# A shorter softplus, another order at the opening, and the second channel half's state sums on VectorE

## What was changed

Softplus: before, ScalarE made seven operations for each channel half and VectorE four: `relu(x+b)`, `log(1+t)` with `t = exp(-|x+b|)`, replaced where `t` is small by `t` times a line times a quadratic. Now the bias is an extra row of the `dt` product, ScalarE makes five operations and VectorE three, and the polynomial of `t` replaces `max(x,0)+log(1+t)` where `x` is under `-log 32`. Opening: the first pair's gate stands ahead of its softplus in banks of its own, the second pair's taps stand ahead of the first transposes, the wait for the last normalised block moves from ahead of the first decays to behind them, and the second half's decays and the next pair's products are slotted one tile earlier or spread otherwise. State sums: chunks 2 and 3 of the second half go from TensorE to VectorE. Two waits of GpSimd on softplus steps go.

```diff
-PE_FROM = (0, 2)
-VECTOR_TILES = [k for k in range(UN) if k // ET >= HC or k // ET < PE_FROM[k % ET]]
+VECTOR_TILES = [k for k in range(UN) if k // ET >= HC or k % ET]
...
-                        act.activation(delta[:, et, :], bank, ACT.Relu, bias=bias)
-                        act.wait_ge(s_at, step(act.activation(bank, bank, ACT.Abs, bias=bias)))
-                        act.wait_ge(s_at, step(act.activation(bank, bank, ACT.Exp, scale=-1.0)))
...
-                        act.activation(lin, bank, ACT.Identity, scale=-LINE_A, bias=1.0)
-                        act.activation(quadratic, bank, ACT.Square, scale=QUAD_S, bias=sq_bias[:, 0:1]).then_inc(s_fac, 1)
...
-                        act.activation(log, bank, ACT.Ln, bias=1.0)
-                        act.activation(mask, bank, ACT.Relu, scale=-1.0, bias=small[:, 0:1]).then_inc(s_lm, 1)
+                        act.wait_ge(s_at, step(act.activation(t, bank, ACT.Abs)))
+                        act.wait_ge(s_at, step(act.activation(t, t, ACT.Exp, scale=-1.0)))
+                        act.activation(mask, bank, ACT.Relu, scale=-1.0, bias=small_x[:, 0:1])
+                        act.activation(log, t, ACT.Ln, bias=1.0).then_inc(s_lm, 1)
+
+                    def log1p_square(i, et):
+                        t, _, _ = log1p_buffers(i, et)
+                        act.wait_ge(s_pos, i * ET + et + 1)
+                        act.activation(front[et], t, ACT.Square, scale=QUAD_S, bias=sq_bias[:, 0:1]).then_inc(s_fac, 1)
...
                     for et in range(ET):
-                        softplus(0, et)
+                        gate_sigmoid(0, et)
+                    for et in range(ET):
+                        softplus_parts(0, et)
+                    for et in range(ET):
+                        log1p_square(0, et)
                     last_rstd()
-                    for et in range(ET):
-                        gate_sigmoid(0, et)
-                    act.wait_ge(s_a, NB)
                     decays(0, 0, 0, NS)
...
-                            if more and k == 7 + (i == 0):
-                                pool.wait_ge(s_r, n * ET + ET)
-                            if more and k == 8 + (i == 0):
-                                pool.wait_ge(s_delta, n * ET + ET)
                             times_c(i, c, et)
...
-                        dve.scalar_tensor_tensor(lin, quadratic, QUAD_C, lin, ALU.add, ALU.mult).then_inc(s_r, 1)
...
-                        dve.tensor_tensor(lin, lin, front[et], ALU.mult).then_inc(s_sd, 1)
-                        dve.wait_ge(s_sd, n + 1)
-                        dve.copy_predicated(log, mask.bitcast(mybir.dt.uint32), lin).then_inc(s_sd, 1)
...
-                        dve.tensor_tensor(delta[:, et, :], delta[:, et, :], log, ALU.add).then_inc(s_delta, 1)
+                        dve.scalar_tensor_tensor(delta[:, et, :], front[et], 0.0, log, ALU.max, ALU.add).then_inc(s_pos, 1)
...
+                        dve.scalar_tensor_tensor(front[et], front[et], QUAD_C, t, ALU.add, ALU.mult).then_inc(s_small, 1)
+                        dve.wait_ge(s_small, i * ET + et + 1)
+                        dve.copy_predicated(delta[:, et, :], mask.bitcast(mybir.dt.uint32), front[et]).then_inc(s_delta, 1)
...
+                    inner_taps(1, 0, 0, KC)
+                    inner_taps(1, 1, 0, KC)
                     transposes(0, 0)
 
-                    summed = {9: (0, 8), 10: (8, 10), 11: (10, 18)}
-                    summed_late = {0: (18, 25), 1: (25, 32)}
+                    summed = {9: (0, 5), 10: (5, 7), 11: (7, 12)}
+                    summed_late = {1: (12, 16)}
```

More of the change, by code:

```diff
@@ L1 @@
+import math
 from contextlib import ExitStack
@@ L34 @@
 EPS = 1e-5
[L35 to L39, removed]
+SMALL_X = -math.log(32.0)
+QUAD_S = 0.5674090461450807
+QUAD_B = -0.44048299952109804
+QUAD_C = 0.8059744998688574
 CBR = 3
 HR = 3
-PE_FROM = (0, 2)
-VECTOR_TILES = [k for k in range(UN) if k // ET >= HC or k // ET < PE_FROM[k % ET]]
+VECTOR_TILES = [k for k in range(UN) if k // ET >= HC or k % ET]
 XW = 32 + 2 * NS
-PACK_IN = [("in_z", EI), ("xp", ET * XW), ("conv_b", ET), ("dt_b", ET), ("a_log", ET * NS), ("dt_w", EI)]
+PACK_IN = [("in_z", EI), ("xp", ET * XW), ("conv_b", ET), ("a_log", ET * NS), ("dt_w", EI)]
 PACK_OUT = [("out_w", ET * D), ("dp", ET)]
@@ L772, in build @@
             bank_y = ps[:, 5, :]
-            ps_y = [ps[:, 5, et * HL:(et + 1) * HL] for et in range(ET)]
+            ps_y = ps[:, 5, 0:HL]
             front = (ps[:, 6, :], ps[:, 7, :])
@@ L779, in build @@
             sq_bias = sb("sq_bias", [128, 1])
-            small = sb("small", [128, 1])
+            small_x = sb("small_x", [128, 1])
             ncb = sb("neg_conv_b", [128, NL, ET])
@@ L787, in build @@
             h = [sb(f"h{k}", [128, NS, CH]) for k in range(HR)]
-            hcp = [sb(f"hc_for_pe{et}", [128, HC - PE_FROM[et], NS, CH]) for et in range(ET)]
+            hcp = sb("hc_for_pe", [128, HC, NS, CH])
             hcd = [sb(f"hc_for_vector{k}", [128, CH, NS]) for k in range(2)]
@@ L800, in build, with gate_bank, gate_sig, dt_c_bank @@
             bt, dtc = sh.bt, sh.dtc
-            dtr, csb, zeros = dtc[0:R, :], dtc[32:32 + NS, :], dtc[CH:CH + NS, 0:EI]
-            gate_sig_of = (quad, sg[0])
+            dtr, dtr_one, csb, zeros = dtc[0:R, :], dtc[0:R + 1, :], dtc[32:32 + NS, :], dtc[CH:CH + NS, 0:EI]
+            def gate_bank(i, et):
+                return front[et] if i else ps[:, et, :]
+            def gate_sig(i, et):
+                return (quad, sg[0])[et] if i else sz[0][:, et, :]
+            def dt_c_bank(i):
+                return front[0] if i else ps[:, 2, :]
             def log1p_buffers(i, et):
                 if et == 0:
-                    return line[:, :], quad[:, :], sg[0][:, :], sg[1][:, :]
-                return sz[i % 2][:, 0, :], sz[i % 2][:, 1, :], u[i % 2][:, 0, :], u[i % 2][:, 1, :]
+                    return line[:, :], sg[1][:, :], sg[0][:, :]
+                p = i % 2 if i else 1
+                return sz[p][:, 0, :], sz[p][:, 1, :], u[i % 2][:, 1, :]
             def vector_turn(i, k):
@@ L830, in build @@
             s_dtp = sem("m_dt_product_ready")
-            s_fac = sem("m_log1p_factors_ready")
             s_lm = sem("m_log_and_mask_ready")
-            s_r = sem("m_log1p_factors_used")
-            s_sd = sem("m_softplus_step")
+            s_pos = sem("m_softplus_of_large_ready")
+            s_fac = sem("m_log1p_square_ready")
+            s_small = sem("m_softplus_of_small_ready")
             s_delta = sem("m_delta_ready")
@@ L932, in inner_taps @@
                             pe.wait_ge(s_xr, i + 1)
-                            if i:
+                            if i > 1:
                                 pe.wait_ge(s_sz, (i - 1) * ET + et + 1)
+                            elif i:
+                                pe.wait_ge(s_delta, et + 1)
                         for k in range(first, last):
@@ L943, in dt_c_product @@
                             pe.wait_ge(s_xb, i * ET + et + 1)
-                            mm = pe.matmul(front[0][0:32 + NS, :], wi(i, "xp", et * XW, 32 + NS), xb[i % 3][:, et, :],
+                            if i == 0 and et:
+                                gate_product(0, 0)
+                            mm = pe.matmul(dt_c_bank(i)[0:32 + NS, :], wi(i, "xp", et * XW, 32 + NS), xb[i % 3][:, et, :],
                                            start=(et == 0), stop=(et == ET - 1))
@@ L958, in dt_product @@
                     def dt_product(i, et):
-                        pe.wait_ge(s_xpc, i * 3 + 2)
+                        if i == 0:
+                            pe.wait_ge(s_init, 7)
+                        pe.wait_ge(s_xpc, i * 3 + (2 if i else 1))
                         if et == 1 and i and i + 1 < PAIRS:
                             pe.wait_ge(s_xr, i + 2)
-                        pe.matmul(front[et], wi(i, "dt_w", et * 128, 128, R), dtr, start=True, stop=True).then_inc(s_dtp, 1)
+                        pe.matmul(front[et], wi(i, "dt_w", et * 128, 128, R + 1), dtr_one, start=True, stop=True).then_inc(s_dtp, 1)
                     def gate_product(i, et):
-                        pe.wait_ge(s_sd, (i * ET + et) * 2 + 1)
-                        pe.matmul(front[et], wi(i, "in_z", et * 128, 128), xr[i % 2], start=True, stop=True).then_inc(s_z, 1)
+                        if i:
+                            pe.wait_ge(s_delta, i * ET + et + 1)
+                        pe.matmul(gate_bank(i, et), wi(i, "in_z", et * 128, 128), xr[i % 2], start=True, stop=True).then_inc(s_z, 1)
                     def transposes(i, c):
@@ L988, in v_product @@
                             pe.wait_ge(s_scan, un - 1)
+                        if un == 0:
+                            pe.wait_ge(s_sz, ET)
                         if un == 1:
                             pe.wait_ge(s_a, NB)
+                            pe.wait_ge(s_xpc, 2)
                         for b in range(2):
@@ L996, in sum_states @@
```

(135 more changed lines are left out.)

11 lines of the change are left out of this document (removed).

## What the kernel has to compute

```python
xb, z = split(x @ in_w.T)                      # 256 channels each
xb = silu(conv(xb, cw) + cb)
delta, Bm, Cm = split(xb @ xp_w.T)
delta = softplus(delta @ dtw.T + dtb)
dA = exp(delta[..., None] * -exp(a_log))       # 16 states a channel
mi = delta[..., None] * Bm[:, :, None, :] * xb[..., None]
v = 0.6 * v + mi_t                             # for each of 512 steps
h = dA_t * h + v
y_t = einsum('ben,bn->be', h, C_t)             # sum over the states
y = (ys + dp * xb) * silu(z)
x = x + y @ out_w.T
```

## Baseline

| what | value |
|---|---|
| time, median of 3 (lowest to highest) | 1056.47 us (1046.7 to 1056.98) |
| profiled execution, its span | 1044.76 us, 1042.9 us |
| TensorE, VectorE busy | 982.2 us (94%), 757.0 us (73%) |
| ScalarE, GpSimd busy | 723.0 us (69%), 660.6 us (63%) |
| mean granted clock of TensorE | 0.92 of full |
| first scan of the first pair | 261.22 us from the start |

### One profiled run, no edit

One profiled execution on the slowest core, in us unless ns is written; L12 is line 12 of the kernel. 1 busy time (PEld: TensorE's weight loads), 2 busy tenths in 40 slices (PEclk: granted clock), 3 DMA queues, 4 the chain that ended last, 5 costly groups with the idle time before them and its releaser, 6 DMA issues. The chain is left out here.

```text
span 1042.9 us, 11520 instructions
## 1 busy us (share of the span) xinstructions
PE 982.2 (94%) x3344; PEld 564.9 (54%) x3344; DVE 757.0 (73%) x1001; ACT 723.0 (69%) x1409; POOL 660.6 (63%) x566
## 2 busy tenths in 40 slices
PE   7999999976899999999999999999989789999998
PEld 3447878742345445454454553544445344588886
DVE  5625556543578999999999999999986956244545
ACT  5458988848766776957868769677450235699996
POOL 0163445511566899898988988989988504444443
PEclk9999999995769989989899899999787889999999
DMA  6220313001111111112112121111124111202030
GB/s 208 82 79 3 107 63 102 1 27 62 40 42 41 61 62 61 63 61 71 51 62 76 53 75 63 61 61 63 61 97 137 49 58 64 81 1 92 2 102 11
DMA packets 28126, 66.63 MB, mean 64 GB/s; under 512 B 4928, under 2 KB 5184, under 8 KB 27936
## 3 DMA queue, kind: packets, MB, share of 16 engines
q1 hardware_dynamic: 28064, 65.90, 18.6%
HBM read 63.39 MB, written 2.49 MB: 63 GB/s over the span
## 5 line engine op out<-in xcount | busy, mean ns | idle before, releaser
L1492 DVE TENSOR_TENSOR_SCAN h<-decay,ps_m 128x1024 f32<-128x1024 f32 x128 | 292.6, 2286 | 23.2 <-PE ps_m L992 15.6
L992 PE MATMUL ps_m<-g,su 80*128 80x512 f32 x512 | 271.3, 656 | 27.8 <-POOL g L1283 12.6
L574 POOL TENSOR_TENSOR hidden_low_f<-hidden_f,hidden_high_f 128x512 fp32r<-128x512 f32 x96 | 124.0, 1292 | 162.0 <-ACT hidden_f L523 162.0
L1181 ACT ACTIVATE decay<-w,aneg 128x256 f32<-128x256 f32 x512 | 212.1, 495 | 11.8 <-DVE w L1397 10.9
L1312 POOL TENSOR_TENSOR hc_for_vector<-h,cb 128x1024 f32<-128x1024 f32 x80 | 191.3, 2391 | 37.7 <-DVE sz L1423 11.4
L992 PEld LDWEIGHTS ps_m<-g,su 80*128 80x128 f32 x512 | 99.9, 207 | 154.2 <-issue 135.9
L1283 POOL TENSOR_TENSOR g<-xn 64x512 f32<-64x512 f32 x128 | 143.9, 1125 | 35.3 <-DVE xn L1451 32.0
L696 DVE TENSOR_TENSOR hidden_low_f<-ps_f,hidden_high_f 128x512 fp32r<-128x512 f32 x96 | 66.4, 692 | 123.0 <-ACT ps_f L520 117.5
L1312 POOL TENSOR_TENSOR hc_for_pe<-h,cb 128x1024 f32<-128x1024 f32 x48 | 115.2, 2401 | 10.4 <-DVE sz L1423 5.4
L1192 ACT ACTIVATE su<-ps_m 64x256 f32<-64x256 f32 x64 | 23.9, 374 | 133.7 <-PE ps_m L975 64.8
L568 POOL TENSOR_TENSOR w_low_f<-w,w_high_f 128x512 fp32r<-128x512 f32 x32 | 39.5, 1298 | 94.5 <-DVE gates_f L661 94.5
(11 more groups left out here) (203 smaller groups left out, 1676.9 us busy)
## 6 DMA issues: line engine op xcount, KB each, us to landing
cb<-c_scratch SPq DMA_DIRECT2D x64, 512.0 KB, 3.6
gates_spread_f<-g_scratch SPq DMA_DIRECT2D x64, 256.0 KB, 4.6
w<-in_w SPq DMA_DIRECT2D x32, 256.0 KB, 5.6
x_res<-in_x SPq DMA_DIRECT2D x4, 256.0 KB, 3.5
x_scratch<-x_res SPq DMA_DIRECT2D x4, 256.0 KB, 4.5
w<-in_conv_w SPq DMA_DIRECT2D x1, 1024.0 KB, 8.7
out_x<-a SPq DMA_DIRECT2D x4, 256.0 KB, 4.3
w<-in_w_in SPq DMA_DIRECT2D x1, 676.0 KB, 9.5
```

The source lines that it names most:

```text
L574: pool.tensor_tensor(hl[:, q % RING, :], hf[:, q % RING, :], hh[:, q % RING, :].bitcast(F32), ALU.subtract)\
L992: mm = pe.matmul(ps[:, 2 * et + b, :], su[c % 2][:, et * 128:(et + 1) * 128], g[c % 2][:, b * NS // 2:(b + 1) * NS // 2, :], start=True, s ...
L1181: act.activation(decay[:, half, et, :, n, :], delta[:, et, half * HL:(half + 1) * HL].rearrange("p (c t) -> p c t", t=CH), ACT.Exp, scale= ...
L1492: dve.tensor_tensor_scan(h[un % HR][:, :, :].rearrange("p n t -> p (n t)"), decay[:, half, et, ch, :, :].rearrange("p n t -> p (n t)"), ps ...
```

## Measured

The kernel now needs 3.2% less time.

The changed kernel takes 1019.7 us in the median (1017.37 to 1039.22) against 1053.97 us: a ratio of 0.9677, 95% interval 0.9608 to 0.9747. Its profiled execution took 1017.37 us with a span of 1015.6 us, 27.3 us under the span of before. Executions of one kernel differ, mostly by 1 to 3%; the ratios leave out those more than 1.5% above the fastest, and the profiled execution of before was one of its faster ones (1044.76 us), so the traces show some 7 us less than the medians.

The account below looks back on a forecast made before the run. The prediction took VectorE to bound the pairs, with its net work as the price. Its terms, -9 us in seven pairs, -6 us in the opening and -2 us at the end, made -17 us: 1039 us, range 1025 to 1052.

Parts of the forecast that it names:

- -6 us for the opening: Before the first scan: gate operations move into ScalarE's idle time, four softplus operations go; -6 us counted.
- The step that the prediction worked out: In the opening, on ScalarE: the first decays should start 6 us sooner.
- VectorE bounds the pairs, so its net work is the price: In the pairs: VectorE never rests, 65.10 of 67 us, and part of TensorE's work can be deferred.
- VectorE's own term: VectorE's work per pair: two more reductions +2.4 us, shorter softplus -3.2 us, net -0.8 us.
- Seven pairs at -1.3 us: All pairs: VectorE's net -0.8 us each, plus gains from lost GpSimd waits and freer TensorE; -9 us together.
- The rival that was named: Less busy TensorE, lower clock longer, scans held up: pairs lose 2 us each, about 1068 us; slower by over 1%: 0.12.
- the -2 us for the end: At the kernel's end: the shorter last sums save 2 us.

## Looking back

### Why the prediction was wrong

It forecast 1039 us (1025 to 1052), as -9 us in the pairs, -6 us in the opening and -2 us at the end, and the time is 1019.7 us. The direction was right; the sum held the wrong terms.

**The main cause of the gain is the opening's new order.** With the old order alone put back the kernel took 1047.8 us, 0.9946 of before, and its second pair started at 347.03 us, where that of the kernel before started at 346.99 us and that of the changed kernel at 330.02 us. The shorter softplus and the moved sums are in that kernel, so these 17.0 us are the order's, at least on top of the new softplus; with the old softplus it was not tried.

**"-6 us for the opening" was the mis-sized term: 17.0 us.** The step that the prediction worked out was right: the first decays start at 244.63 for 250.12 us, 5.5 us sooner, where 6 were forecast (ScalarE's work there wasn't quite without a gap: it waited 1.40 us for TensorE ahead of 248.29 us). The first scan kept 3.7 us of it, since its product now stands behind the second pair's taps, the convolution's products; with the taps put back into the loop it came 5.5 us sooner than before. The prediction stopped at the first scan and took the first pair as one like the others, though it took 85.8 us where a middle pair took 68.4 us. That excess was there to be seen: in the first pair of before VectorE was busy for 63.2 us of 85.8 us, and its waits named TensorE. The changed order shortens that pair by 13.3 us. With the taps alone put back between the first tiles, VectorE waits 6.09 us for the second tile's product and the second pair starts 6.0 us later; with the later slots of the next pair's products and the old spread of the decays put back the first pair takes 5.5 us more. Only a part is the clock: with the old order and 16 extra matmuls, which bring TensorE's granted clock to 1.00 from 243 to 276 us, the second pair starts 4.5 us sooner and 12.5 us are still missing; the first pair then takes 80.6 us at a mean clock of 0.83, where the changed kernel's takes 72.5 us at 0.84.

**"VectorE bounds the pairs, so its net work is the price" is the step that failed.** With the shorter softplus alone, VectorE's busy time in a middle pair fell from 66.16 to 61.99 us and the pair took 68.34 us, as before. TensorE was busy for 67.30 us of it, at a granted clock of 0.93. Two engines were both near full, and the prediction took VectorE for the bound and TensorE's work as deferrable; the 4.2 us taken off VectorE bought nothing in that pair. That TensorE bounds it instead is likely but not shown by itself: with the sums taken off TensorE as well, for 2.4 us more on VectorE, the kernel took 1047.8 us against 1047.74 us. With them gone, a pair at the clock 1.00 takes 63.70 us, with VectorE busy for 63.08 us and TensorE for 60.92: only there is VectorE close to being the bound.

**VectorE's own term was too small, and didn't matter.** Its busy time fell by 2.6 us in a pair (66.16 to 63.55 us at a clock of 0.92 to 0.93), where -0.8 us was forecast. The two reductions cost 2.4 us as said; the softplus and the products with delta went from 10.4 to 5.5 us, where -3.2 us was forecast. The softplus itself fell by 3.9 us, and the larger part of what was missed is the two products with delta, which the prediction left out: each took 1.19 us on average before (347 to 620 us) and 0.68 us after.

**Seven pairs at -1.3 us gave -9 us; the traces have -7.8 us in the six middle pairs and -1.6 us in the last, but that agreement is luck.** At like clocks a pair is 1.9 us shorter (66.4 for 68.35 us at 0.92 to 0.93) and 2.7 us shorter (64.75 for 67.44 us at 0.95), but one pair at 0.84 took 72.5 us and one at 0.81 took 67.26 us, 0.9 us more than before at 0.88. And four more kernels with the new softplus and sums, and the same work in these six pairs, took 406.99, 407.00, 407.01 and 412.99 us there, against 407.19 before and 399.38 in the changed kernel: the -7.8 us can't be put down to the softplus and the sums. With the opening's old order alone put back, the two together are worth 0.5% of the time (0.9946). The rival that was named, that a less busy TensorE gets its lower clock for longer, is in the runs, and the two sides come out even: in the executions behind the ratios, the mean granted clock is 0.935 to 0.941 with the sums moved back to TensorE and 0.917 to 0.921 without, at ratios of 0.9694 and 0.9677; with the old opening it is 0.909 to 0.924 and 0.891 to 0.902, at 1047.74 and 1047.8 us. Of the -2 us for the end, 1.0 us shows behind the last scan.

**What stays open** is which alignment of the engines' work sets the clock in a middle pair. In the changed kernel TensorE waits 1.53 us for GpSimd's kernel product ahead of 415.0 us and again ahead of 481.4 us; its clock falls at about 424 us in the one pair, and stays at 1.00 in the other. So the 28 us between the medians of the two orders are shown for 17.0 us in the opening; the rest sits in middle pairs with the same work in the same order, and was not taken apart. Open too is how the order's 17.0 us split: the gate ahead of the softplus was not tried alone.

### What to carry to other kernels

Where a loop's first round takes longer than the others, price that excess by itself: what is slotted into a loop that is still filling stands ahead of the product that the next engine waits for, and here a better order in that round was worth 17.0 us where relieving VectorE by 4.2 us a round left the round as long as it was. When two engines are both over 95% busy, don't choose the bound by argument: cut one of them alone and see whether the round gets shorter. Compare rounds at the same granted clock.

### What the runs showed of the hardware

Useless work made a kernel faster: 16 extra matmuls in idle places of the opening had TensorE at 2.4 GHz from 243 to 276 us, where it had been at 1.2 GHz until 270 us, and took the kernel from 1047.8 to 1030.72 us (ratios to before 0.9946 and 0.9798). In the traces 4.5 us of it are gained by the start of the second pair; later pairs ran at other clocks too, though nothing in them had changed.

VectorE's predicated copy, with its mask and its data in SBUF, took 1.316 us on average in one group of four while GpSimd worked (347 to 620 us), 0.966 and 0.776 us in the two groups of two, and 0.73 us in the opening, with GpSimd idle. With the data in PSUM it took 0.726 us. The Trainium skill, SBUF — State Buffer, section "SBUF: two separate sides", says that VectorE and GpSimd share one pair of ports as an exclusive lock, and that a VectorE operation with two SBUF inputs takes it against a GpSimd operation that reads SBUF. The trace agrees, though no run moved the data alone:

```profile
L1392 DVE COPY_PREDICATED w<-xn,w 128x512 f32<-128x512 uint32 x4 | 5.3, 1316 | 0.1
...
240.63 0.73 DVE L1392 COPY_PREDICATED w<-xn,w 128x512 f32<-128x512 uint32 x1
```
